# Attentions 1 and 2: output products accumulated in PSUM over all pairs, values made channel-major and turned

**Profile.** The page is one execution under the profiler, slowest core; times in us unless marked ns, Lnnn a source line. Parts: engine busy times, 40 slices in busy tenths (PEclk is TensorE's granted clock), DMA queues, the critical chain, the costliest instruction groups (busy, mean ns, idle before and its releaser), DMA issues.

```text
span 622.3 us, 15769 instructions; the slowest of 8 cores (616.4 to 622.3 us)
## 1 busy us (share of the span) xinstructions
PE 588.7 (95%) x5301; PEld 546.7 (88%) x5301; DVE 409.3 (66%) x1016; ACT 309.0 (50%) x745; POOL 94.8 (15%) x119
## 2 busy tenths in 40 slices
PE   8799898999999899899999999999999899999998
PEld 7798887999999888789998864699998878989997
DVE  1677566988787467669988364489988376961101
ACT  2822224664564255547765235367655647714331
POOL 0122210025433000000000100000100065630100
PEclk9999799999999999999999999999999999999999
DMA  8714425296523025544972131027963100110970
GB/s 240 270 70 137 137 90 184 77 315 229 171 90 100 17 73 201 185 155 141 303 254 91 46 136 69 1 71 215 321 244 152 68 1 2 68 56 17 315 259 10
DMA packets 14299, 86.83 MB, mean 140 GB/s; under 512 B 1612, under 2 KB 2318, under 8 KB 6030
## 3 DMA queue, kind: packets, MB, share of 16 engines
q1 hardware_dynamic: 14222, 85.83, 41.1%
HBM read 85.62 MB, written 0.20 MB: 138 GB/s over the span
## 4 chain that ended last, share of the span: by engine, by line
PE 79%; DVE 6%; issue 6%; ACT 5%; DMA 2%; POOL 1%; DVEq 0%; ACTq 0%; SPq 0%; POOLq 0%
PE ps L289 34%; PE ps L778 5%; PE ps L1178 5%; PE ps L1896 4%; PE ps L189 4%; PE ps L428 3%; PE ps L1910 2%; PE ps L467 1%; DMA f2rowsa<-f_rows 1%; PE ps L1561 1%; PE ps L1351 1%; PE ps L406 1%; PE ps L1375 1%; PE ps L225 1%; PE ps L1341 1%
## 5 line engine op out<-in xcount | busy, mean ns | idle before, releaser
L189 PE MATMUL ps<-mean_sb 128*128 128x128 f32 x360 | 51.8, 287 | 4.1 <-DVE HT L1486 1.6
L189 PEld LDWEIGHTS ps<-mean_sb 128*128 128x128 f32 x360 | 46.7, 200 | 7.3 <-issue 7.1
L2064 DVE TENSOR_TENSOR_SCAN hb<-dA,h,ps 128x256 f32<-128x256 f32 x64 | 42.4, 724 | 8.6 <-ACT dA L1986 4.7
L1304 POOL TENSOR_TENSOR HT<-HT,f0scaled 128x516 f32<-128x516 f32 x8 | 32.3, 4040 | 85.1 <-DVE f0scaled L1237 85.1
L1203 ACT ACTIVATE f0raw<-ps 128x516 f32<-128x516 f32 x36 | 21.9, 608 | 37.7 <-PE ps L289 36.3
L1208 ACT ACTIVATE f3hid<-ps,vecs 128x130 f32<-128x130 f32 x64 | 20.1, 366 | 32.9 <-PE ps L778 32.9
L1896 PE MATMUL ps<-dg,dt 128*128 128x256 f32 x128 | 34.0, 392 | 1.8 <-DVE hb L2064 0.8
L1235 DVE SCALAR_TENSOR_TENSOR f3scaled<-ps,vecs,f3rows 128x130 f32<-128x130 f32 x14 | 4.3, 348 | 40.9 <-PE ps L1178 33.1
L778 PE MATMUL ps<-XN,ring 128*128 128x130 f32 x256 | 30.0, 275 | 0.3 <-DVE XN L254 0.3
L1178 PE MATMUL ps<-f3hid,ring 128*128 128x130 f32 x256 | 30.0, 274 | 0.0
L778 PEld LDWEIGHTS ps<-XN,ring 128*128 128x128 f32 x256 | 29.2, 190 | 0.5 <-issue 0.5
(11 more groups left out here) (774 smaller groups left out, 2072.5 us busy)
## 6 DMA issues: line engine op xcount, KB each, us to landing
ring<-in_w_f_up SPq DMA_DIRECT2D x33, 1024.0 KB, 6.6
ring<-in_w_f_dn SPq DMA_DIRECT2D x25, 1024.0 KB, 9.6
ring<-in_w_a SPq DMA_DIRECT2D x8, 706.0 KB, 17.0
ring<-in_w_a SPq DMA_DIRECT2D x8, 577.5 KB, 5.6
f2rowsb<-f_rows SPq DMA_DIRECT2D x1, 2193.0 KB, 19.3
f2rowsa<-f_rows SPq DMA_DIRECT2D x1, 1548.0 KB, 11.7
f1rowsb<-f_rows SPq DMA_DIRECT2D x1, 1032.0 KB, 12.7
ring<-in_w_a SPq DMA_DIRECT2D x1, 1024.0 KB, 15.4
```

Of the source, the lines that this page charges most:

```text
L189: pe.matmul(ps[:, bank, 0:P], x, x, start=True, stop=True)
L1304: pool.tensor_tensor(self.h[:, :, 0:w], self.h[:, :, 0:w], self.scaled[u % 2], ALU.add).then_inc(self.sem("added"), 1)
L2064: ins = dve.tensor_tensor_scan(hb3[q % HB][:, i, :], dA3[q % DA][:, i, :], state_in(q)[:, i, :], h03[:, ct, n:n + 1], ALU.mult, ALU.add)
```

**Old kernel.**

| what | value |
|---|---|
| time, median of 3 runs | 623.5 us (621.66 to 624.13) |
| the profiled execution's own time | 623.86 us |
| its span on the slowest core (core 1) | 622.3 us; all cores 616.4 to 622.3 us |
| TensorE busy | 588.7 us, 95% of the span |
| VectorE, ScalarE, GpSimd busy | 66%, 50%, 15% |
| one pair of attention 1 in its steady part | 7.5 us (output products at 53.49 and 60.99) |
| one pair of attention 2 in its steady part | 5.82 us (output products at 229.80 and 235.62) |
| longest wait of TensorE in attention 1 | 1.67 us from 68.61; granted clock 0.63 of full speed from 68 to 76 |

**Reference program.**

```python
def _L0_attn_ref(x, ...):           # attention 1: a decayed linear recurrence
    xn = _layer_norm(x, ln_gamma, ln_beta)
    Q = xn @ WQ.T + bQ ; K = xn @ WK.T + bK ; V = xn @ WV.T + bV    # 16 heads of 64
    gate = silu(xn @ Wg.T + bg)
    h = alpha * h + k[:, None] * v[None, :] ; o = q @ h             # for each token, each head
    return x + (o * gate) @ WO.T + bO
def _L1_attn_ref(x, W_qkv, b_qkv, W_o, b_o):   # attention 2
    q, k, v = split(rms_norm(x) @ W_qkv.T + b_qkv)                  # 16 heads of 64
    scores = where(key > query, -inf, q @ k.T)
    attn = softmax(scores, axis=-2)                                 # over the queries
    return (attn @ v) @ W_o.T + b_o
```

**Change tried.** The values' weights are split into halves like the others, and the values are projected channel-major into bank 2, between the mix of pair n and the scores of pair n + 1. ScalarE adds their bias and writes them to SBUF; after the scores TensorE turns them with two transposes, and ScalarE copies the turned values to SBUF. The output products of all eight pairs accumulate in banks 3 and 7, and VectorE adds them to the residual once, after the last pair. VectorE's `tokens` and the per-pair `add` are gone; the product for the last token (`lastp`) moves from the mix to the scores of its pair. In attention 2 VectorE's `take` stands ahead of its `split`. The copies of the value bias over 128 columns leave the weight loads.

```diff
-        lastp, lastv, vl0 = ar.take("lastp", 2), ar.take("lastv", 1), ar.take("vl0", 2)
+        lastp, lastv = ar.take("lastp", 2), ar.take("lastv", 2)
+        vf0 = [ar.take(f"vf0{i}", N) for i in range(2)]
         E0 = -EMIN
+
+        Y_BANKS = (3, 7)
...
-                    pe.wait_ge(sem("a0_xn"), 2)
-                    w = raw("a0", n)[:, 3 * C * P:4 * C * P]
-                    for t in range(2):
-                        for k in range(C):
-                            pe.matmul(ps[:, 7, t * P:(t + 1) * P], XN2[:, k, t * P:(t + 1) * P], w[:, k * P:(k + 1) * P], start=(k == 0), stop=(k == C - 1))
-                    for k in range(C):
-                        mm = pe.matmul(ps[:, 7, 2 * P:2 * P + 1], w[:, k * P:(k + 1) * P], XN2[:, k, N - 1:N], start=(k == 0), stop=(k == C - 1))
                     return mm
 
                 if n == 0:
...
                 else:
                     feature_major(0, 0)
                     feature_major(1, 1).then_inc(sem("a0_proj"), 1)
-                token_major().then_inc(sem("pair_vt"), 1)
+                if n:
+                    pe.wait_ge(sem("pair_vsb"), n)
                 feature_major(2, 2).then_inc(sem("a0_proj"), 1)
+
+            def values(n):
+                pe.wait_ge(sem("a0_vg"), n + 1)
+                w = (wh[n % 2], wl[n % 2])
+                for k in range(C):
+                    mm = split3(pe, ps[:, 2, 0:T], [x[:, (3 * C + k) * P:(3 * C + k + 1) * P] for x in w], [x[:, k, :] for x in xs], k == 0, k == C - 1)
+                mm.then_inc(sem("pair_vt"), 1)
+
+            def turn_values(n):
+                pe.wait_ge(sem("pair_vf"), n + 1)
+                for t in range(2):
+                    mm = pe.transpose(ps[:, 2, t * P:(t + 1) * P], vf0[n % 2][:, t * P:(t + 1) * P], ident)
+                mm.then_inc(sem("pair_vturn"), 1)
 
             def scores(n):
                 pe.wait_ge(sem("a0_prep"), n + 1)
+                pe.matmul(ps[:, 4, BANK - 1:BANK], const("headones"), lastp[:, n % 2:n % 2 + 1], start=True, stop=True)
...
             def mix(n):
                 pe.wait_ge(sem("pair_vsb"), n + 1)
                 if n == HP - 1:
-                    keep_clock(pe, 10)
-                pe.wait_ge(sem("pair_added"), n + 1)
-
-                pe.matmul(ps[:, 3, 0:1], const("headones"), lastp[:, n % 2:n % 2 + 1], start=True, stop=True).then_inc(sem("a0_last"), 1)
+                    keep_clock(pe, 10, bank=0)
                 for h in range(2):
...
             project(0)
             keep_clock(pe, 5, bank=6)
+            values(0)
             scores(0)
+            turn_values(0)
             project(1)
             for n in range(HP):
                 mix(n)
                 if n + 1 < HP:
+                    values(n + 1)
                     scores(n + 1)
+                    turn_values(n + 1)
                 output(n)
...
-                    act.wait_ge(sem("a0_proj"), 2 * n - 2)
-                act.copy(wh[n % 2], raw("a0", n)[:, 0:3 * C * P]).then_inc(sem("pair_wh"), 1)
+                    act.wait_ge(sem("pair_vt"), n - 1)
+                act.copy(wh[n % 2], raw("a0", n)[:, 0:4 * C * P]).then_inc(sem("pair_wh"), 1)
...
                 act.activation(g0[n % 2], ps[:, 2, 0:N], ACT.Silu, bias=w[:, 1283:1284]).then_inc(sem("a0_vg"), 1)
-                if n + 2 < HP:
-                    split(n + 2)
+                if 2 <= n + 1 < HP:
+                    split(n + 1)
+                act.wait_ge(sem("pair_vt"), n + 1)
+                act.activation(vf0[n % 2], ps[:, 2, 0:N], ACT.Identity, bias=w[:, 1282:1283]).then_inc(sem("pair_vf"), 1)
+                act.wait_ge(sem("pair_vturn"), n + 1)
+                act.copy(vt0[n % 2], ps[:, 2, 0:2 * P].rearrange("p (a b) -> p a b", b=P)).then_inc(sem("pair_vsb"), 1)
                 if n >= 4:
...
-            def tokens(n):
-                w = raw("a0", n)
-                dve.wait_ge(sem("pair_vt"), n + 1)
-                dve.tensor_scalar(vl0[:, n % 2:n % 2 + 1], ps[:, 7, 2 * P:2 * P + 1], w[:, 1282:1283], None, ALU.add)
-                dve.tensor_tensor(vt0[n % 2], ps[:, 7, 0:2 * P].rearrange("p (a b) -> p a b", b=P), over(w[:, 1284:1284 + P], 2), ALU.add)\
-                    .then_inc(sem("pair_vsb"), 1)
-
             def mask(n):
                 dve.wait_ge(sem("pair_s"), 2 * n + 2)
                 for h in range(2):
                     dve.copy_predicated(at0[h], const("causal").bitcast(u32), ps[:, 4 + h, 0:SCW]).then_inc(sem("a0_at"), 1)
+                dve.wait_ge(sem("pair_vf"), n + 1)
+                dve.tensor_tensor(lastv[:, n % 2:n % 2 + 1], vf0[n % 2][:, N - 1:N], ps[:, 4, BANK - 1:BANK], ALU.mult).then_inc(sem("a0_lastv"), 1)
 
             def gate(n):
                 g = g0[n % 2]
-                dve.wait_ge(sem("a0_last"), n + 1)
-                dve.tensor_tensor(lastv, vl0[:, n % 2:n % 2 + 1], ps[:, 3, 0:1], ALU.mult).then_inc(sem("a0_lastv"), 1)
                 dve.wait_ge(sem("pair_o"), n + 1)
                 dve.wait_ge(sem("a0_vg"), n + 1)
                 dve.tensor_tensor(og0[:, 0:N - 1], ps[:, 6, 0:N - 1], g[:, 0:N - 1], ALU.mult)
                 dve.wait_ge(sem("a0_lastv"), n + 1)
-                dve.scalar_tensor_tensor(og0[:, N - 1:N], ps[:, 6, N - 1:N], lastv, g[:, N - 1:N], ALU.add, ALU.mult).then_inc(sem("pair_og"), 1)
...
-                for d in range(C):
-                    ins = dve.tensor_tensor(HT[:, d, 0:N], HT[:, d, 0:N], ps[:, 3 + 3 * d, 0:N], ALU.add)
-                ins.then_inc(sem("pair_added"), 1)
+                dve.scalar_tensor_tensor(og0[:, N - 1:N], ps[:, 6, N - 1:N], lastv[:, n % 2:n % 2 + 1], g[:, N - 1:N], ALU.add, ALU.mult).then_inc(sem("pair_og"), 1)
+
+            def add():
+                dve.wait_ge(*Halves("a0").summed())
+                dve.tensor_tensor(HT[:, 0, 0:N], HT[:, 0, 0:N], ps[:, Y_BANKS[0], 0:N], ALU.add).then_inc(Halves("a0").added()[0], 1)
+                dve.wait_ge(sem("pair_y"), HP)
+                dve.tensor_tensor(HT[:, 1, 0:N], HT[:, 1, 0:N], ps[:, Y_BANKS[1], 0:N], ALU.add).then_inc(sem("pair_added"), 1)
 
             prep(0)
-            tokens(0)
             residual()
             dve.wait_ge(sem("a0_zero"), 2)
             mask(0)
             prep(1)
-            tokens(1)
             for n in range(HP):
                 gate(n)
                 if n + 2 < HP:
...
                     mask(n + 1)
                 if n >= 4:
                     f0.low_up(dve, 0, n - 4)
-                add(n)
                 if n + 2 < HP:
                     prep(n + 2)
-                    tokens(n + 2)
+            add()
...
-                    pe.wait_ge(sem("pair_vsb"), HP + n)
                     pe.wait_ge(sem("pair_qk"), HP + n)
                 w = (wh[n % 2], wl[n % 2])
                 mm = staged3(pe, [(ps[:, i, 0:T], [([x[:, (i * C + k) * P:(i * C + k + 1) * P] for x in w], [x[:, k, :] for x in xs]) for k in range(C)])
                                   for i in range(2)], lambda: pe.wait_ge(sem("pair_xl"), 2 + 2))
                 mm.then_inc(sem("a1_proj"), 1)
-                v = raw("a1", n)[:, 2 * C * P:3 * C * P]
+
+            def values(n):
+                if n:
+                    pe.wait_ge(sem("pair_vsb"), HP + n)
+                w = (wh[n % 2], wl[n % 2])
+                for k in range(C):
+                    mm = split3(pe, ps[:, 2, 0:T], [x[:, (2 * C + k) * P:(2 * C + k + 1) * P] for x in w], [x[:, k, :] for x in xs], k == 0, k == C - 1)
+                mm.then_inc(sem("pair_vt"), 1)
+
+            def turn_values(n):
+                pe.wait_ge(sem("pair_vf"), HP + n + 1)
                 for t in range(2):
-                    for k in range(C):
-                        pe.matmul(ps[:, 7, t * P:(t + 1) * P], XN2[:, k, t * P:(t + 1) * P], v[:, k * P:(k + 1) * P], start=(k == 0), stop=(k == C - 1))
-                for k in range(C):
-                    mm = pe.matmul(ps[:, 7, 2 * P:2 * P + 1], v[:, k * P:(k + 1) * P], XN2[:, k, N - 1:N], start=(k == 0), stop=(k == C - 1))
-                mm.then_inc(sem("pair_vt"), 1)
+                    mm = pe.transpose(ps[:, 2, t * P:(t + 1) * P], vf1[n % 2][:, t * P:(t + 1) * P], ident)
+                mm.then_inc(sem("pair_vturn"), 1)
...
             def mix(n):
-                pe.wait_ge(sem("pair_added"), HP + 1 + n + 1)
                 if n == HP - 1:
-                    keep_clock(pe, 7)
+                    keep_clock(pe, 7, bank=0)
                 pe.wait_ge(sem("a1_vs"), n + 1)
...
-                act.copy(wh[n % 2][:, 0:2 * C * P], raw("a1", n)[:, 0:2 * C * P]).then_inc(sem("pair_wh"), 1)
+                act.copy(wh[n % 2][:, 0:3 * C * P], raw("a1", n)[:, 0:3 * C * P]).then_inc(sem("pair_wh"), 1)
...
             take(0)
+            take_values(0)
             exps(0)
+            turned_values(0)
             take(1)
             for n in range(HP):
                 if n + 2 < HP:
                     split(n + 2)
+                if n + 1 < HP:
```

(79 more changed lines are left out.)

**Effect.** New time over old: 1.0245, so slower.

The changed kernel takes 638.3 us (median of 4 runs, 637.5 to 639.25) against 623.2 us before: a ratio of 1.0245, 95% interval 1.0219 to 1.0272. It is 15 us slower. Executions in which the cores of one die ran at a lower clock and took over 1% longer are left out of all times and ratios here.

A forecast was written before the change was run, and what follows sets the result against it. TensorE was taken as the limit in both attentions. Attention 2's 7 to 8 us, attention 1's 2 us and under 1 us for the first gate were summed to about +9 us: 632 us, range 623 to 638.

The forecast's parts named there:

- TensorE's own work would hardly change: Both attentions: a pair loses 1.23 us of token-major values, gains split products and transposes; 0 to 3 us less in all.
- the adds taken from VectorE: Both attentions: the adds VectorE loses are not waited for, except in the last pair.
- the token-major products had filled a wait: Attention 2: 1.23 us of filler leave the gap from scores to mix; about 1.1 us more a period, 7 to 8 us over seven.
- The values were put at 0.7 to 0.8 us: Attention 2: the values' products now stand between mix and scores, adding 0.7 to 0.8 us.
- The copy was put at 0.48 us: Attention 2: ScalarE copies the turned values behind the exponentials before VectorE may scale them, about 0.48 us.
- scores would wait for the decay products: Attention 1: less work before VectorE's decay products end, scores wait 0.2 to 0.5 us; 0.2 to 0.4 us a pair, 2 us.
- The first values would wait for the first gate: Start of attention 1: the first values wait for the first gate, under 1 us.
- The rival named for the other side: Whole kernel: ScalarE and VectorE run ahead, TensorE never waits, saved work and adds leave 619 us; chance of faster 0.18.

**Why the prediction named the cause and missed the size.**

The main cause is the longer period of attention 2, from the mix of one pair to that of the next: 6.98 us against 5.82 us. In the new order the values' products stand between the mix and the scores, and the copy of the turned values between the exponentials and the scaling, so both lengthen the loop that TensorE now waits on. With attention 2 alone put back the kernel took 629.3 us instead of 638.3, and with only these two pieces of work moved, and all else of the change kept, 627.2 us; the 4 us that are left over the time before lie in attention 1.

- **TensorE's own work would hardly change, 0 to 0.2 us a pair less.** Right for a steady pair of attention 2 at full clock: busy 5.73 us instead of 5.82. The busy time of the whole run rose from 588.7 to 591.2 us, with longer stretches at half clock in it. Of the adds taken from VectorE TensorE had waited for one, 1.63 us, ahead of the last pair of attention 2.
- **In attention 2 the token-major products had filled a wait; without them, with the values' products in the loop and the copy behind the exponentials, a period would grow by 1.1 us, seven by 7 to 8 us.** The mechanism is right, and the sum too: 1.16 us a period, and 7.5 us from first to last mix on the slowest core. But the two terms missed in opposite directions, so the close sum is partly luck. The values were put at 0.7 to 0.8 us; they take 0.92 us in the chain of waits, and with them moved behind the projection a period was 0.91 us shorter. The copy was put at 0.48 us; the time from the scores' end to the scaled values grew from 3.45 to 3.78 us (238.94 to 242.72), and with the copy moved ahead of the exponentials a period was 0.33 us shorter. The copy's record of 0.38 us overlaps the one before it: in the chain of waits it takes 0.27 us. The Trainium skill, "TensorE: Matmul & The Clock Gate", section "Part 4: PE-mode transpose", says that a transpose's output goes to PSUM and needs a copy by VectorE behind it. The trace agrees on the copy and has it on ScalarE, 0.37 to 0.39 us for every pair.
- **In attention 1 scores would wait for the decay products, 0.2 to 0.4 us a pair, 2 us in all.** The wait is there, 0.4 to 0.7 us in most pairs, and steady pairs at full clock take 7.65 to 7.95 us instead of 7.5 to 7.6. The size was too small: from first to last mix the loss is 2.9 us on the slowest core and 4.4 us on the mean of all. In the run with the wait at the start filled (next step) it is 3.7 us on the mean, and 1.6 us of that is the last interval, 7.33 to 8.25 us at full clock on all eight cores instead of 6.25 to 6.63: the values' products and two transposes stand in it, but no projection that could have lost its token-major products. A further wait in the scores, which no record explains, comes with a lower clock behind it. It stands in the fifth interval before (1.12 to 1.67 us on seven cores), in the sixth in the run with the filled start and in the seventh in the changed kernel; in the first two the interval takes 10.9 us on the mean, so there the wait only moved. Why it comes stays open.
- **The first values would wait for the first gate, for under 1 us.** This is the step that failed: the wait itself was taken for the whole cost. The projection ahead of it had lost its token-major products too, so TensorE sat idle for 2.1 to 2.3 us instead of 0.75 to 1.3, and on five of eight cores it then ran at 1.2 GHz, half its clock, for about 7 us (10 us on core 4). On the three cores that kept the clock the first mix started at 34.55 to 34.87 us, earlier than in the kernel before (34.96 to 36.78), so without the lower clock this start cost nothing; on the slowest core the first mix came 3.6 us later. With five more products in that wait, whose result nobody reads, it fell to 1.0 us, the clock from 30 to 40 us was 0.99 or 1.00 on all cores and the kernel took 635.6 us instead of 638.3. The Trainium skill's page "TensorE: Matmul & The Clock Gate", section "What's actually happening", says that a gate passes the array's clock according to how busy TensorE has been. The trace agrees on five cores, 0.50 behind the idle stretch, and 0.99 or 1.00 on all eight where it was filled; on three cores the unfilled stretch left 1.00.
- **Not forecast at all:** the weight splits of attention 2 grew from 512 to 768 columns, and two of them stand on VectorE ahead of the norm's subtraction. Before, they took 1.29 us there; after, 1.82 us, and the subtraction (L262) starts behind them. Timeline of VectorE, before and after:

```profile
208.62 1.29 DVE L1432 TENSOR_TENSOR wl<-ring,wh 128x512 fp32r<-128x512 f32 x2
```

```profile
214.91 1.82 DVE L1449 TENSOR_TENSOR wl<-ring,wh 128x768 fp32r<-128x768 f32 x2
216.64 0.75 DVE L262 TENSOR_TENSOR XC<-HT,ps 128x258 f32<-128x258 f32 x2
```

From the last mix of attention 1 to the first of attention 2 the slowest cores took 129.82 us before and 130.35 us after; it is 0.5 us more on the mean of the cores too. With attention 2 put back, the smaller splits with it, this stretch took 129.5 to 129.6 us on every core, and with only the copy ahead of the exponentials 129.9 to 130.1 us; no run changed the splits alone.

The forecast sum was 9 us, the low end of its own terms, which add up to 9 to 11 us. On the slowest cores the traces give 3.6 + 2.9 + 0.5 + 7.5 - 0.5 = 14 us, and the largest missing term is the lower clock at the start of attention 1: 3.6 us there, where under 1 us stood. On the mean of the eight cores the start counts 1.3 us, and the loop of attention 1 misses more, 4.4 us where 2 us stood. Six of the eight cores also ran at the lower clock in attention 2; three of these had done so at the start of attention 1 as well (last section). The rival named for the other side, engines that run ahead so that TensorE never waits, did not come about: TensorE waited 10.7 us in all for the scaled values of attention 2.

**What to carry to other kernels.**

When work is taken off an engine that is full, ask which wait that work had been filling; where a chain over other engines is nearly as long as the filler, the saved time comes back as idle time. Work that no one in the chain needs yet belongs into the wait, not into the loop: here the same six products cost 0.9 us ahead of the scores and almost nothing behind the projection. And a wait of TensorE is not priced by its length alone: look at the granted clock behind it.

**What the runs showed of the hardware that was not expected.**

The same wait of TensorE lowered the clock on some cores and not on others of the same execution. In the changed kernel TensorE idles 2.07 us ahead of the first mix of attention 2 on core 0 and on core 4 alike. Timeline of core 0, and its stretches behind that mix (busy time of PE, PEld, DVE, ACT, POOL, then PEclk, DMA share, GB/s):

```profile
225.08 0.66 PE L1366 MATMUL ps<-at,vs 128*64 128x257 f32 x4 [2.07 <-DVE vs L1477]
```

```profile
226.00:228.00 2.00, 2.00 (x9) 1.77 (x10) 1.35 (x3) 0.24 (x1) 0.00 (x0) 0.50 0.01 4
228.00:230.00 2.00, 2.00 (x19) 1.76 (x18) 0.22 (x1) 0.24 (x1) 0.00 (x0) 0.72 0.04 8
```

The same two views of core 4:

```profile
228.91 0.66 PE L1366 MATMUL ps<-at,vs 128*64 128x257 f32 x4 [2.07 <-DVE vs L1477]
```

```profile
228.00:230.00 2.00, 1.09 (x10) 0.88 (x11) 0.76 (x4) 1.27 (x3) 0.00 (x0) 1.00 0.04 8
230.00:232.00 2.00, 2.00 (x23) 1.75 (x23) 1.25 (x3) 0.48 (x1) 0.00 (x0) 1.00 0.01 4
```

On core 0 the clock fell to half and the next period took 8.49 us (225.08 to 233.57); on core 4 it stayed and the period took 6.98 us (228.91 to 235.89). From first to last mix, six cores took 50.1 to 50.5 us in attention 2 and two took 48.88 us. The waits of 1.25 us in the later periods lowered it nowhere: those are 6.97 to 7.00 us on every core. But length alone does not tell: in attention 1 of core 4 a wait of 1.12 us among the scores, ahead of 93.03 us, was followed by a clock of 0.57 from 94 to 96 us.
